# Column sums computed once from the table, a last mask in four pieces, and a longer wait on VectorE

### What does this kernel compute?

```python
output = einsum('bsi,oi->bso', x, W) + b
diff = einsum('bsi,bio->bso', x, 2 * mask - 1)     # mask: 32 x 512 x 512, int32
x = x + output + diff * coeff[:, None, None]
Wc = weights[condition]                            # 16 x 32 x 32 -> 32 x 32 x 32
x = x + einsum('bct,bcd->bdt', x, Wc)
```

### What does the change do?

Ahead of the loop VectorE now sums the table `cw` over its rows (it has 1 added on the diagonal already), and four matmuls pick the sums of every batch through the one-hot matrix into `gat[:, 1, 0:G]`, from where `finish` reads them; the matmul with ones in each group of the loop goes. The two adds that make `wT` become one. The last mask comes in four pieces: half, a quarter, and two eighths of 256 columns. VectorE waits at its end for all stores, as SyncE does.

```diff
-    PIECES = [(0, 2), (2, 3), (3, 4)]
+    PIECES = [(0, 2 * D), (2 * D, 3 * D), (3 * D, 3 * D + D // 2), (3 * D + D // 2, 4 * D)]
...
-            for t, ready, count in [(0, wT_done, T), (2, coeff_ready, 1)]:
-                dve.wait_ge(ready, count)
-                nc.vector.tensor_tensor(wT[:, t:t + 2, :], acc[:, t:t + 2, :],
-                                        ones_w[:, t:t + 2, :], ALU.add)\
-                    .then_inc(wT_ready, 1)
+            dve.wait_ge(coeff_ready, 1)
+            nc.vector.tensor_tensor(wT[:, :, :], acc[:, :, :], ones_w[:, :, :], ALU.add).then_inc(wT_ready, 1)
+            dve.wait_ge(cw_ready, 1)
+            nc.vector.tensor_reduce(cw_sums[:, :], cw[:, :].rearrange("n (c d) -> n d c", c=C), AX_X, ALU.add)\
+                .then_inc(cw_sums_ready, 1)
...
-                nc.vector.scalar_tensor_tensor(y[p0:p1, g, :], bias_all[p0:p1, :], gat[p0:p1, g % 2, 0:1],
+                nc.vector.scalar_tensor_tensor(y[p0:p1, g, :], bias_all[p0:p1, :], gat[p0:p1, 1, g:g + 1],
...
-            dve.wait_ge(piece_landed[0], 16)
-            convert(B - 1, 0, 2)
-            dve.wait_ge(piece_landed[2], 16)
-            convert(B - 1, 3, T).then_inc(signs, 1)
+            for n in (0, 2, 3):
+                dve.wait_ge(piece_landed[n], 16)
+                done = convert(B - 1, *PIECES[n])
+            done.then_inc(signs, 1)
...
+            dve.wait_ge(stored, 16 * G + 16)
...
+            pe.wait_ge(cw_sums_ready, 1)
+            for j in range(BG):
+                nc.tensor.matmul(gat[S * j:S * j + S, 1, 0:G], cw_sums[:, :],
+                                 onehot[:, 0, :].rearrange("n (g j) -> n j g", j=BG)[:, j, :], start=True, stop=True)
...
                     pe.wait_ge(staged, turn + (first + BG))
-                    nc.tensor.matmul(gat[:, g, 0:1], w2_now[0:C, g, :], ones[0:C, 0:1], start=True, stop=True)
```

More of the change, by code:

```diff
@@ L95, in cond_resid_kernel @@
         onehot = sb("onehot", [P, T, B])
+        cw_sums = sb("cw_sums", [P, C])
         acc = pb("acc", [P, BG, D])
@@ L108, in cond_resid_kernel @@
         cw_ready = sem("cw_ready")
+        cw_sums_ready = sem("cw_sums_ready")
         lane_ready = sem("lane_ready")
@@ L153, in _ @@
             sp.wait_ge(acc_done, B - SLOTS)
-            for n, (t0, t1) in enumerate(PIECES):
-                lo, hi = D * t0, D * t1
+            for n, (lo, hi) in enumerate(PIECES):
                 sp.dma_start(raw[:, SLOTS - 1, lo:hi], mask_v[B - 1, :, lo:hi]).then_inc(piece_landed[n], 16)
@@ L257, in _, with convert @@
                                     factors[:, :, :], ALU.mult).then_inc(coeff_ready, 1)
-            for t, ready, count in [(0, wT_done, T), (2, coeff_ready, 1)]:
-                dve.wait_ge(ready, count)
-                nc.vector.tensor_tensor(wT[:, t:t + 2, :], acc[:, t:t + 2, :],
-                                        ones_w[:, t:t + 2, :], ALU.add)\
-                    .then_inc(wT_ready, 1)
-            def convert(b, t0, t1):
-                lo, hi = D * t0, D * t1
+            dve.wait_ge(coeff_ready, 1)
[3 more added lines that the diff above has]
+                .then_inc(cw_sums_ready, 1)
+            def convert(b, lo, hi):
                 return nc.vector.tensor_scalar(sgn[:, b % SLOTS, lo:hi], raw[:, b % SLOTS, lo:hi],
@@ L278, in _ @@
                     dve.wait_ge(mask_landed[b % SLOTS], 16 * (b // SLOTS) + (0 if b % SLOTS == 1 else 16))
-                convert(b, 0, T).then_inc(signs, 1)
+                convert(b, 0, T * D).then_inc(signs, 1)
                 if b == 2:
@@ L325, in _ @@
             pe.wait_ge(x_landed[1], 16)
-            pe.wait_ge(wT_ready, 2)
+            pe.wait_ge(wT_ready, 1)
             for t in range(T):
```

### What did one profiled run look like?

The page is one execution under the profiler, slowest core; times in us unless marked ns, Lnnn a source line. Parts: engine busy times, 40 slices in busy tenths (PEclk is TensorE's granted clock), DMA queues, the critical chain, the costliest instruction groups (busy, mean ns, idle before and its releaser), DMA issues.

```text
span 97.5 us, 1594 instructions
## 1 busy us (share of the span) xinstructions
PE 86.6 (89%) x664; PEld 34.5 (35%) x664; DVE 54.7 (56%) x49; ACT 25.9 (27%) x40; POOL 24.6 (25%) x31
## 2 busy tenths in 40 slices
PE   0059979999999999999999999999999997999950
PEld 0058964123243324331532253243323431433210
DVE  0010734989209952992596387557557555768260
ACT  0005269004042222224031413132222222223520
POOL 6970030009206500820190047007000700000000
PEclk9999999999999999999999999999999999999997
DMA  2999999999999999999999999999999999999983
GB/s 37 393 424 423 410 417 423 417 420 427 427 420 417 420 423 420 427 420 420 423 420 417 430 420 423 417 427 413 427 427 417 420 427 417 420 413 391 403 314 96
DMA packets 6519, 38.88 MB, mean 399 GB/s; under 512 B 741, under 2 KB 741, under 8 KB 2166
## 3 DMA queue, kind: packets, MB, share of 16 engines
q1 hardware_dynamic: 6480, 38.80, 97.0%
q10 hardware_dynamic: 38, 0.07, 0.2%
HBM read 36.77 MB, written 2.10 MB: 399 GB/s over the span
## 4 chain that ended last, share of the span: by engine, by line
PE 86%; POOL 5%; DVE 4%; issue 1%; ACT 1%; POOLq 0%
PE acc L343 31%; PE acc L348 29%; PE mix L353 12%; PE acc L303 4%; PE mix L335 4%; PE gat L369 3%; DVE wT L261 2%; PE acc L312 2%; POOL y L184 2%; POOL y L182 2%; DVE y L272 2%; PE gat L331 1%; PE gat L308 1%; ACT x L229 1%; DVE onehot L254 0%
## 5 line engine op out<-in xcount | busy, mean ns | idle before, releaser
L268 DVE TENSOR_SCALAR sgn<-raw,coeffs 128x2048 f32<-128x2048 int32 (+2 forms) x33 | 43.5, 1344 | 13.5 <-DMA raw<-in_mask_Bx4096x_ik_dram 13.5
L343 PE MATMUL acc<-wT,x_now 128*32 128x512 f32 x256 | 38.9, 598 | 0.0
L348 PE MATMUL acc<-sgn,x_now 128*32 128x512 f32 x256 | 37.6, 594 | 0.8 <-ACT x L229 0.7
L229 ACT ACTIVATE x<-acc 128x512 f32<-128x512 f32 x31 | 18.5, 598 | 54.6 <-PE acc L348 54.6
L201 POOL COPY x_now<-xT 128x512 f32<-128x512 f32 x8 | 10.8, 1347 | 39.0 <-DVE y L272 37.7
L348 PEld LDWEIGHTS acc<-sgn,x_now 128*32 128x32 f32 x256 | 9.9, 109 | 19.2 <-issue 12.7
L272 DVE SCALAR_TENSOR_TENSOR y<-bias_all,gat,mix 128x512 f32<-128x512 f32 (+2 forms) x9 | 6.8, 753 | 16.5 <-PE mix L353 16.4
L353 PE MATMUL mix<-x,w_now 128*32 128x512 f32 (+1 forms) x80 | 15.2, 514 | 0.0
L343 PEld LDWEIGHTS acc<-wT,x_now 128*32 128x32 f32 x256 | 9.3, 109 | 11.3 <-issue 9.1
L204 POOL COPY w_now<-w 128x128 f32<-128x128 f32 x8 | 8.1, 1016 | 7.7 <-DVE w L282 7.7
L303 PE MATMUL acc<-ident,x 128*128 128x128 f32 x16 | 3.7, 422 | 6.0 <-POOL y L184 6.0
(11 more groups left out here) (32 smaller groups left out, 21.7 us busy)
## 6 DMA issues: line engine op xcount, KB each, us to landing
raw<-in_mask_Bx4096x_ik_dram SPq DMA_DIRECT2D x29, 1024.0 KB, 14.9
sgn<-in_x_dram SPq DMA_DIRECT2D x2, 1024.0 KB, 7.9
raw<-in_mask_Bx4096x_ik_dram SPq DMA_DIRECT2D x1, 2048.0 KB, 13.7
out_dram<-y SPq DMA_DIRECT2D x7, 256.0 KB, 15.4
x<-in_L_cond_W_dram SPq DMA_DIRECT2D x1, 1024.0 KB, 4.8
raw<-in_mask_Bx4096x_ik_dram SPq DMA_DIRECT2D x1, 512.0 KB, 16.1
raw<-in_mask_Bx4096x_ik_dram SPq DMA_DIRECT2D x2, 256.0 KB, 16.5
out_dram<-y SPq DMA_DIRECT2D x1, 192.0 KB, 2.2
```

The lines of the kernel that those rows point to most:

```text
L229: return nc.scalar.activation(x1[:, b % SLOTS, :], acc[:, b % BG, :], ACT.Copy)
L268: return nc.vector.tensor_scalar(sgn[:, b % SLOTS, lo:hi], raw[:, b % SLOTS, lo:hi], twice_c[:, b:b + 1], minus_c[:, b:b + 1], ALU.mult, A ...
L343: nc.tensor.matmul(acc[S * t:S * t + S, j, :], x_now[:, g, t, S * j:S * j + S], wT[:, t, :], start=True, stop=False)
L348: last = nc.tensor.matmul(acc[S * t:S * t + S, j, :], x_now[:, g, t, S * j:S * j + S], sgn[:, BG * g + j, D * t:D * t + D], start=False, s ...
```

### What were the times without the change?

| | before |
|---|---|
| median of 3 runs | 99.39 us (99.36 to 99.46) |
| profiled execution, time | 99.7 us |
| its span | 97.5 us |
| TensorE busy (matmuls) | 86.6 us, 89% |
| VectorE busy | 54.7 us, 56% |
| ScalarE busy | 25.9 us, 27% |
| GpSimd busy | 24.6 us, 25% |
| moved over the span | 38.88 MB, 399 GB/s |

### What happened to the run time?

Change in run time: +2.6%.

| | before | changed |
|---|---|---|
| median | 99.48 us (6 runs, 99.36 to 99.78) | 102.25 us (6 runs, 101.84 to 102.44) |
| profiled execution, time | 99.7 us | 102.44 us |
| its span | 97.5 us | 97.3 us |
| time less span, profiled execution | 2.2 us | 5.14 us |
| TensorE busy | 86.6 us | 83.7 us |

The ratio is 1.0262, 95% interval 1.0236 to 1.0288: 2.6% slower. The span became 0.2 us shorter. In the six runs of the changed kernel the time exceeds the span by 4.74 to 5.14 us; in 51 runs of the kernel before, made beside the later experiments, by 1.75 to 2.35 us (a 52nd ran at a granted clock of 0.587, took 148.73 us and is left out of every median). So the loss lies where the profile's span does not reach.

The account below looks back on a forecast made before the run. The prediction took the mask stream to keep pace with TensorE in the loop, so that the end counts; -0.26 + 0.03 us took 99.39 to 99.15 us, range 98.8 to 99.5 (faster 0.54, same 0.34, slower 0.12).

Parts of the forecast that it names:

- The mask stream bounds the loop, so time taken off TensorE turns into waiting: In the loop, masks arrive at 421 to 422 GB/s; almost all of TensorE's 1.7 us net gain turns into waiting.
- The eight matmuls with ones cost TensorE 0.31 us each: In the loop, taking out the eight column-sum matmuls of 0.31 us each takes 2.5 us off TensorE.
- The reduction takes 1.2 us and is hidden: Ahead of the loop, summing 1,024 elements takes some 1.2 us, hidden in VectorE's 2.81 us idle before its first mask.
- The four new matmuls cost about 0.8 us: Ahead of the loop, four tiny matmuls on TensorE cost about 4 x 0.2 us, estimated from a 0.25 us one-column pass.
- The last signed matmuls start 0.26 us earlier, as the last piece needs 0.35 us in place of 0.55: At the end, the last piece lands at about 90.6; last signed matmuls start at about 91.1 in place of 91.36.
- The closing wait of VectorE counts for nothing: At the kernel's end, VectorE's wait for the stores ends with SyncE's own and was given no cost.
- -0.26 + 0.03, so 99.39 becomes 99.15: The sum for the whole kernel: terms of -0.26 and +0.03 us take 99.39 to 99.15 us.
- The one way to a slower end that was named (99.65 us): At the end, half-sized rows and queued stores land the last piece 0.4 us later, lengthening the exit; slower had 0.12.

### Why was the prediction wrong?

The main cause: the change makes TensorE's program eight instructions longer, 449 to 457, and at that length the chip takes 2.8 to 3.1 us more between the last instruction of the kernel and the end of the execution. The kernel before with nothing but eight idle instructions more on TensorE took 102.54 us against 99.48, with its span unchanged (97.4 to 97.7 us). The changed kernel without its four new matmuls, which leaves TensorE 441 instructions and all else of the change in place, took 99.16 us. And the changed kernel with 32 idle instructions more on TensorE (489) had 1.8 us outside its span, where without them it has 4.7 to 5.1.

Point by point:

- *The mask stream bounds the loop, so time taken off TensorE turns into waiting.* Right. TensorE went from 18.00 to 16.82 us busy between 47 and 65 us while the stream stayed at 421 GB/s, and loads landed 16.0 us after issue in place of 14.9.
- *The eight matmuls with ones cost TensorE 0.31 us each.* They cost more: where TensorE never paused, the last instructions of successive groups on VectorE (`finish`) were 9.08 us apart before (29.28 and 38.36 us) and 8.61 us apart in the changed kernel (28.99 and 37.60), 0.47 us less per group. It made no difference to the end, as the gain turned into waiting.
- *The reduction takes 1.2 us and is hidden.* Hidden, but it took 2.07 us, and of 2.81 us of idle time 0.77 were left. The 1.2 us of a wT add over as many elements were no measure for it; whether the reduction itself or its reading of the table column by column makes the difference, no run here shows.
- *The four new matmuls cost about 0.8 us.* Too much: their eight passes show 0.25 us in all, and the loop starts 0.17 us later than before (20.13 against 19.96). The same four matmuls are 16 of TensorE's 457 instructions, and it is as instructions, not as work, that they cost: sixteen idle waits that added the same eight instructions cost as much.
- *The last signed matmuls start 0.26 us earlier, as the last piece needs 0.35 us in place of 0.55.* The direction was right, the size was not: 0.08 us. The two pieces of 256 columns are converted one behind the other from 90.40 us on, 0.74 us together, and end at 91.14; the one of 512 began at 90.67 and ended at 91.22. Half the columns took two thirds of the time (0.37 against 0.55, about as estimated). But the last piece landed at 90.69 us, 0.05 later than the old last quarter, and VectorE was busy until 90.77 with the piece before it, for which the forecast had no term.
- *The closing wait of VectorE counts for nothing.* Right: the kernel before with that wait alone took 99.31 us against 99.48, ratio 0.9998.
- *-0.26 + 0.03, so 99.39 becomes 99.15.* This is the step that failed. (The two terms give 99.16, and the smaller pieces enter with 0.03 where the text before gives them 0.05, which is also what they measured; neither matters here.) The sum was made of what lies within the span, and its result, 0.23 us less, is about what the span shows (97.5 to 97.3). That agreement is in part luck: only 0.07 us of it is there when the last two instructions of VectorE start (93.25 against 93.32), the rest lies behind them. The sum was then carried over to the device time, as if the 2 us between span and time were the same for any program. They were 2.2 us before and 5.14 after. The price of the change in instructions, by engine, had no term: it was put at nothing without a reason. The one way to a slower end that was named (99.65 us) did allow a longer exit, but laid it to the stores and VectorE's wait.

The page "Runtime: NRT & Kernel Launch" of the Trainium skill, section "Instruction fetch mechanics", says that a sequencer fetches its own instructions in blocks of 16 KB, and that a taken branch to a target outside of what is loaded forces a fetch before execution can go on. Packets of that size are in the traces here, and a block's edge near the end of TensorE's program would fit the runs: 441 and 449 instructions have the short time outside the span, 453 and 457 the long one, and 489 the short one again, with the fetch at 23 to 24 us. That it is such an edge is an inference from these lengths and packets, and whether the branch of TensorE's loop has a part in it, no run here shows. The section also says that crossing an edge is mostly hidden. Here the fetch in the mask stream was not hidden, and the measurement decides: it made the later masks 1.1 to 1.2 us late. If the cost behind the end comes from such an edge too, then that one was not hidden either, with about 3 us.

Shown is that the length of TensorE's program decides it. Not shown is what the chip does in the added time. At each of these lengths but 489 the trace shows one 16 KB packet of instructions behind the last instruction of the kernel, and after that nothing but the record of the clock. In the five traces with 441 or 449 instructions that record ends within 0.05 us of the packet's end; with 457 it goes on for 2.7 to 2.8 us, in three traces, and with 453 for 2.0 us, after a packet that came 1.5 us later than before. Why three runs with 453 instructions differ by 1.9 us is open, and so is where exactly the range of bad lengths begins and ends between 449 and 489.

### What carries over to other kernels?

When a time and its span move apart, compare time less span first, and look at the lengths of the engines' programs as a possible cause; here eight idle instructions added to one engine, with nothing else changed, brought the whole loss back. A change that trades executed work for program text (work taken out of a loop and put ahead of it) can cost microseconds in a kernel of 100, and a version of it with another length should be tried before the idea is dropped. Where a DMA stream is full from start to end, work taken off the compute engines buys only what it moves at the last piece.

### What did the runs show of the hardware that was not expected?

- The time outside the span was 1.74 to 2.46 us with TensorE programs of 441, 449 and 489 instructions, 3.8 to 5.7 us with 453 (three runs), and 4.74 to 5.15 us with 457.
- One 16 KB fetch of instructions in the middle of a full stream delayed all later masks by 1.1 to 1.2 us, though it is 0.04% of the 38.87 MB that the kernel moves. It sat on one of the 16 engines for 1.06 us; of the mask then in flight, fifteen of the 16 parts landed on time (by 25.85 us, where all 16 were in by 25.82 without the fetch) and the last 1.2 us late, at 27.03.
- TensorE took about 0.11 us for each instruction at its head that held only waits already met (40 of them in 4.4 us).
- The recorded clock ends 0.23 to 0.24 us past the time of the execution in all eleven traces, the long times and the short ones (99.94 to 99.7, 102.68 to 102.44), so it shows on which side of the span time was added.
